# Router transposes and products of seven batches moved to the end of the attention

### What does this kernel compute?

```
mod = (silu(c) @ wmod).reshape(8, 6, 1, 128)          # sa, ca, ga, sb, cb, gb
h = layernorm(x) * (1 + ca) + sa                      # x is 8 x 256 x 128
x = x + ga * attention(h)                             # 16 heads of 64, causal, relative bias
h2 = layernorm(x) * (1 + cb) + sb
logits = h2.reshape(2048, 128) @ Wr + br              # 8 experts: the router
top_vals, top_idx = top_k(logits, 2)
w = softmax(top_vals)
... each expert takes its 320 best tokens; FFN by expert; scatter back; layer norm
x = x + gb * ffn(h2)
```

### Which lines change?

The transposes and products of batches 0 to 6 leave the steps 12 to 36. In step 36, behind the transposes of the last attention output, TensorE transposes all 14 tiles in four parts, into banks 3, 5, 7 and 0, and then does the 14 products. ScalarE copies the parts to SBUF (into `S2`, no longer needed by then) and takes the root between the second part and the third. The last batch goes through VectorE's copy as before, in step 40. All logits are in bank 1, and one addition of 128x128 makes `lg`. The wait of a step's output transposes on `lg_copied` is gone, and the waits on `lg_copied` ask for 1 in place of B.

```diff
-        ON_LAST, H2_LAST = 4, 2
+        ON_LAST, H2_LAST, LOGITS = 4, 2, 1
+        H2_PARTS = ((0, 4, 3), (4, 8, 5), (8, 12, AUX), (12, 14, 0))
...
+        def h2T_of(lo, hi):
+            return S2[:, :, :, :].rearrange("p r h t -> p (r h t)")[:, 2 * T + lo * P:2 * T + hi * P]
 # sync
-            sp.wait_ge(h2_made, B)
+            sp.wait_ge(h2_made, B - 1)
+            sp.wait_ge(h2_last, 1)
...
-            sp.wait_ge(lg_copied, B)
+            sp.wait_ge(lg_copied, 1)
 # scalar
                 if at == LAST_O:
-                    act.wait_ge(var_made, 1)
-                    nc.scalar.activation(nw2[:, 2, :], nw2[:, 0, :], ACT.Sqrt).then_inc(root_made, 1)
+                    for i, (lo, hi, bank) in enumerate(H2_PARTS):
+                        if i == 2:
+                            act.wait_ge(var_made, 1)
+                            nc.scalar.activation(nw2[:, 2, :], nw2[:, 0, :], ACT.Sqrt).then_inc(root_made, 1)
+                        act.wait_ge(h2T_ready, i + 1)
+                        nc.scalar.activation(h2T_of(lo, hi), banks[:, bank, 0:(hi - lo) * P],
+                                             ACT.Copy).then_inc(h2T_copied, 1)
 # tensor
-                h2_transposed(at < GROUPS)
                 if at % NHG == 1 and 2 <= w_at(at) <= B:
                     pe.wait_ge(oT_copied, w - 1)
-                    if w_at(at) >= 3:
-                        pe.wait_ge(lg_copied, w - 2)
...
                     last.then_inc(oN_ready, 1)
+                    pe.wait_ge(attn_made, B - 1)
+                    for lo, hi, bank in H2_PARTS:
+                        pe.wait_ge(h2_made, hi // TPB)
+                        for t in range(lo, hi):
+                            last = tr(banks[:, bank, (t - lo) * P:(t - lo + 1) * P], hn[:, t, :], ident[:, :])
+                        last.then_inc(h2T_ready, 1)
+                    for i, (lo, hi, bank) in enumerate(H2_PARTS):
+                        pe.wait_ge(h2T_copied, i + 1)
+                        for t in range(lo, hi):
+                            mm(banks[:, LOGITS, t * E:(t + 1) * E], h2T_of(t, t + 1), wr_sb[:, :],
+                               start=True, stop=True)
+                if at == STEPS - 1:
+                    pe.wait_ge(h2_last, 1)
+                    for t in range(TPB):
+                        last = tr(banks[:, H2_LAST, t * P:(t + 1) * P], hn[:, NT - TPB + t, :], ident[:, :])
+                    last.then_inc(h2T_ready, 1)
+                    pe.wait_ge(h2T_copied, len(H2_PARTS) + 1)
+                    for t in range(TPB):
+                        n = NT - TPB + t
+                        last = mm(banks[:, LOGITS, n * E:(n + 1) * E], h2T[:, t * P:(t + 1) * P], wr_sb[:, :],
+                                  start=True, stop=True)
+                    last.then_inc(lg_ready, 1)
                 transposed(2)
-                h2_transposed(GROUPS <= at)
...
-                if at % NHG == 0 and w_at(at) >= 3:
-                    pe.wait_ge(h2T_copied, w - 2)
-                    for t in range(TPB):
-                        last = mm(banks[:, h2_bank(w - 3), T + t * E:T + (t + 1) * E], h2T[:, t * P:(t + 1) * P],
-                                  wr_sb[:, :], start=True, stop=True)
-                    last.then_inc(lg_ready, 1)
 # vector
-                if at % NHG == 0 and w_at(at) >= 3 and at != LAST_O:
-                    h2_copy(w - 3)
...
-                    h2_copy(b - 1)
                     dve.wait_ge(root_made, 1)
...
-                    last.then_inc(h2_made, 1)
-                    lg_copy(b - 1)
+                    last.then_inc(h2_last, 1)
...
-                if at % NHG == 0 and w_at(at) >= 3 and at != LAST_O:
-                    lg_copy(w - 3)
+                if at == STEPS - 1:
+                    dve.wait_ge(h2T_ready, len(H2_PARTS) + 1)
+                    v.tensor_copy(h2T[:, :], banks[:, H2_LAST, 0:T]).then_inc(h2T_copied, 1)
+                    dve.wait_ge(lg_ready, 1)
+                    v.tensor_tensor(lg[:, :, :], banks[:, LOGITS, 0:NT * E].rearrange("p (t e) -> p t e", t=NT),
+                                    br_bc[:, :].unsqueeze(1).to_broadcast([P, NT, E]), op=ALU.add).then_inc(lg_copied, 1)
```

More of the change, by code:

```diff
@@ L240, in adaln_attention_moe_kernel @@
         o_ready, oT_copied = sem("o_ready"), sem("oT_copied")
-        oN_ready, h2_made = sem("oN_ready"), sem("h2_made")
+        oN_ready, h2_made, h2_last = sem("oN_ready"), sem("h2_made"), sem("h2_last")
         h2T_ready, h2T_copied = sem("h2T_ready"), sem("h2T_copied")
@@ L387, in has @@
             return 0 <= at - lag < GROUPS
-        def h2_bank(b):
-            return H2_LAST if b == B - 1 else AUX
+        def h2T_of(lo, hi):
+            return S2[:, :, :, :].rearrange("p r h t -> p (r h t)")[:, 2 * T + lo * P:2 * T + hi * P]
         def attention(eng, step):
@@ L567, in _ @@
             attention(pool, step)
-            pool.wait_ge(lg_copied, B)
+            pool.wait_ge(lg_copied, 1)
             nc.gpsimd.memset(expert_row[:, :, :], 0.0).then_inc(rows_made, 1)
@@ L891, in outputs @@
                     last.then_inc(o_ready, 1)
[L893 to L900, removed]
-                    for t in range(TPB):
-                        last = tr(banks[:, h2_bank(w - 3), t * P:(t + 1) * P], hn[:, 2 * (w - 3) + t, :], ident[:, :])
-                    last.then_inc(h2T_ready, 1)
                 if at == 2 * NHG - 1:
@@ L1358, in step @@
                     low(hTk[:, par, LO, :], banks[:, AUX, 0:T], hTk[:, par, HI, :]).then_inc(hT_copied, 1)
-                if at % NHG == 0 and w_at(at) >= 3 and at != LAST_O:
-                    lg_copy(w - 3)
+                if at == STEPS - 1:
[4 more added lines that the diff above has]
+                                    br_bc[:, :].unsqueeze(1).to_broadcast([P, NT, E]), op=ALU.add).then_inc(lg_copied, 1)
             attention(dve, step)
-            dve.wait_ge(lg_copied, B)
+            dve.wait_ge(lg_copied, 1)
             dve.wait_ge(const_made, CONSTS)
```

### What does the profiler show before the change?

How to read it: one execution, slowest core, us unless ns; L and a number is a source line. 1 busy time by engine, 2 the same in 40 slices (tenths; PEclk the granted TensorE clock), 3 DMA queues, 4 the chain that set the end, 5 groups by cost and what they waited for, 6 DMA issues and landing times.

```text
span 440.6 us, 8072 instructions
## 1 busy us (share of the span) xinstructions
PE 367.1 (83%) x2552; PEld 321.7 (73%) x2552; DVE 339.0 (77%) x1315; ACT 280.5 (64%) x846; POOL 199.2 (45%) x216
## 2 busy tenths in 40 slices
PE   2768999999999999999999999999747657999200
PEld 0756889998999899899899999888536534787100
DVE  3767798899989989989988998996777775343167
ACT  1438878888887898798888888886410051564103
POOL 4037686853444435444353364265230008777500
PEclk9969999999999999999999999999958859999755
DMA  9896000000000000000000000000079503360053
GB/s 186 256 349 130 0 2 2 1 1 2 1 1 1 2 1 1 1 2 1 1 1 2 0 2 2 0 1 2 1 145 329 103 2 42 48 32 30 0 192 95
DMA packets 35226, 21.74 MB, mean 49 GB/s; under 512 B 16584, under 2 KB 32344, under 8 KB 35056
## 3 DMA queue, kind: packets, MB, share of 16 engines
q1 hardware_dynamic: 31888, 18.32, 16.1%
q0 software_dynamic: 1280, 1.67, 3.9%
q10 hardware_dynamic: 2016, 1.25, 1.0%
HBM read 16.64 MB, written 5.57 MB: 50 GB/s over the span
## 4 chain that ended last, share of the span: by engine, by line
PE 63%; DVE 18%; DMA 7%; ACT 3%; issue 3%; POOL 3%; SPq 3%; POOLq 0%; ACTq 0%; DVEq 0%
PE banks L814 15%; PE banks L816 14%; PE banks L815 14%; PE banks L855 8%; PE banks L1056 4%; DMA mod<-mod_dram 2%; DVE S L1223 2%; DVE kT L1228 2%; PE banks L990 2%; DMA y_got<-ye_dram 1%; DVE u_r L1228 1%; DVE pT L1228 1%; SPq L419 1%; POOL S L536 1%; DMA wmod_sb<-in_L_wmod_dram 1%
## 5 line engine op out<-in xcount | busy, mean ns | idle before, releaser
L536 POOL TENSOR_TENSOR S<-S,rowinv 128x512 f32<-128x512 f32 x64 | 93.9, 1468 | 127.7 <-DVE rowinv L1250 127.6
L640 ACT ACTIVATE S<-S,rowmin 128x128 f32<-128x128 f32 (+1 forms) x256 | 113.6, 447 | 34.9 <-DVE rowmin L1223 34.9
L1223 DVE CUSTOM_DVE_ANT_0 S<-banks,bias_sb 128x128 f32<-128x128 f32 (+1 forms) x256 | 76.0, 352 | 17.3 <-PE banks L816 17.2
L1228 DVE TENSOR_TENSOR pT<-banks,pT 128x512 fp32r<-128x512 f32 x96 | 65.7, 684 | 6.3 <-ACT pT L653 5.9
L855 PE MATMUL banks<-ident,S 128*128 128x128 f32 x384 | 57.7, 273 | 3.4 <-DVE pT L1228 2.6
L653 ACT ACTIVATE pT<-banks 128x512 fp32r<-128x512 f32 x96 | 56.1, 585 | 3.3 <-PE banks L855 3.3
L640 ACT ACTIVATION_READ_ACCUMULATOR S<-S,rowmin 128x1 f32 x256 | 49.0, 191 | 0.0
L855 PEld LDWEIGHTS banks<-ident,S 128*128 128x128 f32 x384 | 44.1, 140 | 4.9 <-DVE pT L1228 3.6
L1228 DVE TENSOR_TENSOR kT<-banks,kT 128x512 fp32r<-128x512 f32 x64 | 43.0, 687 | 5.1 <-ACT kT L683 4.5
L683 ACT ACTIVATE kT<-banks 128x512 fp32r<-128x512 f32 x64 | 37.3, 597 | 13.3 <-PE banks L816 10.2
L1228 DVE TENSOR_TENSOR u_r<-banks,u_r 128x512 fp32r<-128x512 f32 x64 | 43.5, 679 | 3.0 <-ACT u_r L665 3.0
(11 more groups left out here) (270 smaller groups left out, 872.4 us busy)
## 6 DMA issues: line engine op xcount, KB each, us to landing
mod<-mod_dram SPq DMA_DIRECT2D x1, 2304.0 KB, 10.5
bias_sb<-band_dram SPq DMA_DIRECT2D x1, 2048.0 KB, 10.3
y_got<-in_L_ffn_W_dram SPq DMA_DIRECT2D x1, 2048.0 KB, 15.6
ye_dram<-zeros SPq DMA_DIRECT2D x1, 1024.0 KB, 13.9
h_dram<-hn SPq DMA_DIRECT2D x1, 1024.0 KB, 8.8
ye_dram<-hn SPq DMA_DIRECT2D x1, 1024.0 KB, 11.4
y_got<-ye_dram ACTq DMA_DIRECT2D x2, 512.0 KB, 6.3
xr<-in_L_attn_x_dram SPq DMA_DIRECT2D x1, 896.0 KB, 8.3
```

What stands on the lines that cost most here:

```text
L536: t_(part, part, rowinv[:, r, HG * k:HG * k + HG].unsqueeze(2) .to_broadcast([P, HG, hi - lo]), op=ALU.mult).then_inc(normed, 1)
L640: nc.scalar.activation(part, part, ACT.Exp, scale=-1.0, bias=rowmin[:, r, k:k + 1], accum_out=rowsum[:, r, k:k + 1]).then_inc(expd, 1)
L1223: v.tensor_tensor_reduce(out=dst, in0=src, in1=row, scale=-1.0, scalar=3e38, op0=ALU.add, op1=ALU.min, accum_out=rowmin[:, r, col:col + 1] ...
L1228: return v.tensor_tensor(dst, src, high.bitcast(f32), op=ALU.subtract)
```

### How fast was the old version?

| | before |
|---|---|
| median of 3 runs | 441.89 us (441.37 to 441.9) |
| the profiled execution's own time, and its span | 442.3 us, 440.6 us |
| busy, share of the span: PE, PEld, DVE, ACT, POOL | 83%, 73%, 77%, 64%, 45% |
| chain that ended last, by engine | PE 63%, DVE 18%, DMA 7%, ACT 3%, issue 3%, POOL 3%, SPq 3% |
| ScalarE copy of 128x512 f32 out of PSUM (L653), mean | 585 ns |
| last addition to `lg` (L1289) starts | 324.64 us |

### Did it help?

Change in run time: -0.86%.

The changed kernel takes 438.65 us (median of 5 runs, 436.78 to 439.89), before 441.89 us (median of 5, 441.37 to 443.07): a ratio of 0.9914, 95% interval 0.9889 to 0.9939, so 3.2 us less. The profiled execution took 436.78 us with a span of 435.0 us, which is the fastest of the five; the profiled one of before had a span of 440.6 us. The difference of the two spans, 5.6 us, is therefore larger than that of the medians, and not all of it need be the change's.

The account below looks back on a forecast made before the run. The prediction took TensorE to set the pace through the attention, busy 154.11 of 155 us. From 441.9 us it took 3.0 for the full steps and 0.6 for step 32, and added 0.1 at the end: 438.4 us, range 437.0 to 441.0.

Parts of the forecast that it names:

- the five full steps: Steps 12, 16, 20, 24 and 28: the router's work leaving TensorE's order saves 3.35 us, counted as 3.0.
- That discount: In steps 12, 16, 20, 24 and 28: some of the 3.35 us turns into waits on VectorE, leaving 3.0 us.
- the step where the drain begins: Step 32: TensorE's 0.76 us idle for the copy and 0.52 us of loads go; VectorE stays busy, so 0.6 us gained.
- At the end: After the attention: moved transposes, products and copies plus a larger bias add sum to 0.1 us lost (0.5 gained to 1.8 lost).
- 14 products of about 0.225 us: At the attention's end: 3.15 us in all, done about 0.2 us after the last transposes began before.
- VectorE's copy that leaves the chain of the last layer norm: At the attention's end: VectorE loses a 0.42 us copy, of which some 0.2 us delayed the root's reciprocal.
- The forecast's way to a slower kernel: Clock drops before the 14 end products (7 us on the path), half the steps' gain lost: 443.5 us; slower's chance 0.09.

### Why was the forecast right, and by what it came about?

The kernel went from 441.89 to 438.65 us; 438.4 us was forecast, with a range of 437.0 to 441.0. The main cause: in the attention's full steps TensorE is busy for over 99% of the time (154.11 of 155 us before) and sets the pace, and the change takes 0.68 us out of its order in each of five of them. With only that TensorE work put back, the stretch of those steps took 257.48 us, against 257.46 before the change and 254.04 with it, and the whole 442.05 us. With only VectorE's part put back (a 128x256 copy and a 128x16 addition in each) it took 254.00 us and the whole 439.14 us. Measured beside these two, the kernel before took 442.45 us (median of 13).

Step by step:

- The forecast counted 3.0 us for the five full steps: 5 x 0.67 us of transposes and products, less 0.35 us for waits on VectorE that might come up. That discount was wrong: the stretch became shorter by 3.42 us, 0.68 us a step. VectorE was busy 140.89 of 155 us before, 142.34 with the change, and even its own old work put back cost nothing.
- 0.6 us was counted for the step where the drain begins, in which TensorE waited for a copy. It was 0.71 us, and with that chain alone put back 0.75 us. Everything up to the last output's copy moved with it (18.79 us from there, as before). The forecast had TensorE gain more and VectorE hold some of it back, and so it came: in the next step VectorE's addition to the scores, which had waited 0.57 us for TensorE, now waits for nothing, and TensorE waits 0.75 us for VectorE's copy.
- At the end 0.1 us was counted as lost, between 0.5 gained and 1.8 lost, on the ground that 14 products of about 0.225 us nearly fit behind VectorE's layer norm and that the clock might last. Their cost was right (28 passes in 3.21 us at full clock). 0.2 us was counted for VectorE's copy that leaves the chain of the last layer norm; it was 0.32 us (the norm was done 5.25 us after the last output's copy had begun, 4.93 with the change). The sum of this step hangs on the clock. The stretch from the last output's copy to the first reduction over the logits was 7.78 us before; four profiles of kernels with the moved work show 7.20, 7.64, 8.27 and 8.43 us, a mean of 7.89. In the first the granted clock was 1.00 up to the last product, whose four weight loads took 0.52 us; even there the last two transposes began 0.2 us late, behind the 14 products. In the last it was 0.50 from about 4.7 us after the copy had begun, the products took 3.78 us, the last two transposes began 0.7 us after VectorE had made their input, and the last loads took 0.93 us. With the moved work left out the stretch took 7.55 us (one profile), with a clock that had fallen in an idle time of 4.33 us. So the moved work is neither free nor on the path as such: the stretch was up to 0.4 us shorter with it where the clock held, and up to 0.9 us longer where it didn't.
- The forecast's way to a slower kernel had the clock drop before the 14 products, which would then take 7 us, and half of the gain in the steps lost. The clock did fall among the products in two of the four profiles, but only after more than three quarters of their passes: they took 3.62 and 3.78 us. In the steps nothing was lost; the whole 3.42 us came.

Put together, 3.42 + 0.71 - 0.1 gives 4.0 us. The medians differ by 3.2 us; the interval of the ratio, 2.7 to 4.9 us, holds both. The -0.1 is the weakest term, as the profiles aren't a fair sample: that of the changed kernel is its fastest run of five, those with an end of 8.43 and 8.27 us are the slowest of ten and of four. That the forecast came within 0.3 us of the median is in part luck: the attention's steps gave 4.1 us where 3.6 were counted, and 0.9 us of them doesn't show in the medians' difference of 3.2. What took it lies outside those steps, in stretches that differ from run to run (the end and the experts' stage with the clock); their share in a median run was not measured. The 5.6 us between the two profiled spans hold more that isn't shown to be the change's: 0.56 us ahead of the first score, in a stretch that the change doesn't touch (32.54 us, and 32.67 to 33.21 in the five other kernels), an end that kept its clock, and 0.32 us behind the first reduction. The spread of the changed kernel's runs (436.78 to 439.89 us) goes with the mean granted clock of each only in part (0.931 for the fastest, 0.921 for one of the two slowest, 0.924 for the other). A further place shows in the traces: from VectorE's first writing of the list of the experts' tokens (`token_of`) to the start of the last expert's last transposes the time was 48.76 us before, 48.75 with the change and 48.99 with the old transposes, copy, products and addition put back in the first draining step alone, but 50.35 and 50.08 us in the two other kernels (TensorE's or VectorE's work put back in the full steps), where the clock fell during the first expert's products (0.62 and 0.66 over 4 us, against 1.00). The code of that stage is the same in all, and in all of them TensorE waits for gathered rows before it. Whether the clock falls there more often since the change was not tried.

The Trainium skill, "TensorE: Matmul & The Clock Gate", section "What's actually happening", says that the clock is set by how busy the array has lately been, and that the same kernel changes over to full speed at different points from run to run. These traces show the like for the fall to half speed: among four kernels with the same instructions at the end, the clock fell about 4.7, 4.9, 5.5 and 7.6 us after the last output's copy had begun. The same page of the Trainium skill, "TensorE: Matmul & The Clock Gate", section "LDWEIGHTS (loading the stationary operand)", gives a load's time by its columns alone, 107 ns for 128 as an estimate by its formula; the 8-column products here, at 0.115 us a pass, cost about that.

### What carries over to other kernels?

Where one engine is busy for 99% of a pipelined stage, look for small work in its order: here it was worth its whole length in every step (0.68 us of 0.67 counted). Find that length by the start-to-start time of its neighbours, and move the work to a stretch where that engine waits anyway. Relief of the second-busiest engine (91% here, 0.58 us a step) was worth nothing in these steps. Work moved into a latency-bound end isn't judged by whether it fits the gap alone: look at the clock at which it and what follows it will run, in more than one profile.

### What did the runs show of the hardware?

- An f32 product with an 8-column moving operand costs 0.23 us of TensorE at full clock in either place (14 of them 3.21 us, two of them 0.45 us): about twice a 128x128 transpose, which goes in one pass (14 of them 1.56 us).
- TensorE at 6.01 busy us of 7.00 (transposes and 8-column products) kept the 2.4 GHz level to the last product in one profile. In another it went to 1.2 GHz in the middle of those products, after 4.2 us without a gap. So the level can fall in a run of work without a gap; what triggers it was not isolated.
- The fall costs more than the slower products: what waits behind them pays too (four loads 0.93 in place of 0.52 us).
